# Attention's first steps: row logits ahead of v in two pairs of banks, batch 1's rows normalised in the retention, output weights' low part on GpSimd

## The diff under test

The rows of batch 0 are issued ahead of v, and v's two halves are put in steps 0 and 1. For the first eight pairs of batch 0, while banks 2 and 3 hold no transposed logits, the row logits alternate between the two pairs of banks. The statistics and normalised rows of batch 1 are made at the end of the retention. VectorE's first rotation of the last queries goes ahead of the second half of `zl`. The low part of the output weights is subtracted by GpSimd in step 13, not by VectorE in step 10, and its high part is cast in step 12, not 9.

```diff
@@ retention, VectorE, last body
                 for half, m in enumerate(halves):
                     dve.wait_ge(zh_done, b * 2 + 1 + half)
                     nc.vector.tensor_tensor(zl[:, m, :], z[:, m, :], as_f32(zh[:, m, :]), ALU.subtract).then_inc(zl_done, 1)
-                first_take(1, 1)
+                    if half == 0:
+                        first_take(1, 1)
+                second_norm(own)
                 add_output(b)
...
+            def second_norm(own):
+                for t in range(TB):
+                    own.step(nc.vector.bn_stats(out=st[:, t, :], in_=X[:, TB + t, :]))
+                nc.vector.tensor_copy(spare[:, :], st[:, 0, 0:1])
+                for t in range(TB):
+                    last = nc.vector.bn_aggr(out=mv[:, t, :], in_=st[:, t, :])
+                own.step(last)
+                nc.vector.tensor_scalar(var[:, :], mv[:, :, 1], EPS, None, ALU.add).then_inc(var_done, 1)
+                dve.wait_ge(rstd_done, B + 2)
+                dve.wait_ge(tx_done, B + 1)
+                for t in range(TB):
+                    last = nc.vector.tensor_scalar(xn[:, t, :], X[:, TB + t, :], mv[:, t, 0:1], rstd[:, t:t + 1],
+                                                   ALU.subtract, ALU.mult)
+                last.then_inc(xn_done, 1)
@@ retention, GpSimd, last body
-                for n in range(2):
-                    first_sum(1, n)
-                    first_low(1, n)
+                first_sum(1, 0)
+                first_low(1, 0)
+                first_sum(1, 1)
+                root(B + 1)
+                first_low(1, 1)
@@ attention
+        def row_bank(g, p):
+            return 2 * (p % 2) if fresh(g) and p < LAGS else 0
@@ rows
-                pe.wait_ge(mx_done, g * HP + (p + 1))
+                if not (fresh(g) and p < LAGS):
+                    pe.wait_ge(mx_done, g * HP + (p + 1))
+                elif p >= 2:
+                    pe.wait_ge(mx_done, p)
...
-                        last = nc.tensor.matmul(rt[:, e, t * S:(t + 1) * S], qT[r, p, t * P:(t + 1) * P], kT[r, p, :], start=True, stop=True)
+                        last = nc.tensor.matmul(rt[:, row_bank(g, p) + e, t * S:(t + 1) * S], qT[r, p, t * P:(t + 1) * P], kT[r, p, :], start=True, stop=True)
@@ logits
+                if fresh(g) and p == 0:
+                    pe.wait_ge(mx_done, LAGS + 1)
@@ TensorE, body
-                    if isinstance(b, int) and b == 0 and i == 0:
-                        for n in range(2):
-                            use(0, "v", n, (0, 1))
                     for d, p in pairs(i, live, 0):
                         rows(b + d, p)
+                    if isinstance(b, int) and b == 0 and i < 2:
+                        use(0, "v", i, (0, 1))
@@ VectorE, body
-                    if isinstance(b, int) and b == 0 and i == 10:
-                        low_weights()
...
-                        if not fresh(b + d):
+                        if not fresh(b + d) and not second(b + d):
                             statistics(b + d, own)
...
-                            if not fresh(b + d):
+                            if not fresh(b + d) and not second(b + d):
                                 normalize(b + d, t)
@@ ScalarE, body
-                        if i == 9:
+                        if i == 12:
                             act.wait_ge(raw_in, 16)
                             nc.scalar.copy(wh[:, 2, :], raw[:, :]).then_inc(wh_done, 1)
-                        if i == 1:
-                            for n in range(2):
-                                take(0, "v", n)
+                        if i in (1, 2):
+                            take(0, "v", i - 1)
@@ GpSimd, body
+                    if isinstance(b, int) and b == 0 and i == 13:
+                        pool.wait_ge(wh_done, 1)
+                        nc.gpsimd.tensor_tensor(wl[:, 2, :], raw[:, :], as_f32(wh[:, 2, :]), ALU.subtract).then_inc(wl_done, 1)
```

More of the change, by code:

```diff
@@ L78, in __init__ @@
         self.kset = [ac, hi, bs, lo]
+        self.xn = None
         self.chunk_in = [nc.alloc_semaphore("b_chunk_in%d" % f) for f in range(4)]
@@ L113, in retention @@
         xn = sb("xn", [P, TB, C])
+        first.xn = xn
         pos, freq = sb("pos", [P, NT, 2]), sb("freq", [P, 2, 4])
@@ L1237, in use @@
                         pe.wait_ge(xn_done, g)
+                    rows_n = first.xn if second(g) else xn
                     for m in range(KT):
-                        last = nc.tensor.transpose(out[:, m * P:(m + 1) * P], xn[:, n, m * P:(m + 1) * P], ident[:, :])
+                        last = nc.tensor.transpose(out[:, m * P:(m + 1) * P], rows_n[:, n, m * P:(m + 1) * P], ident[:, :])
                 elif what == "k":
@@ L1366, in maximum @@
                 nc.vector.tensor_reduce(out=mx[:, :, 2 * p:2 * p + 2].rearrange("p t e -> p e t"),
-                                        in_=rt[:, 0:2, :].rearrange("p e (t s) -> p e t s", s=S), op=ALU.max, axis=AX.X).then_inc(mx_done, 1)
+                                        in_=rt[:, row_bank(g, p):row_bank(g, p) + 2, :].rearrange("p e (t s) -> p e t s", s=S), op=ALU.max, axis=AX.X).then_inc(mx_done, 1)
             def negate(g, k, own):
@@ L1465, in lead_low @@
                                         as_f32(lead.xh[0][:, :, at]), ALU.subtract).then_inc(lead.xl_done, 1)
-            def low_weights():
-                dve.wait_ge(wh_done, 1)
-                nc.vector.tensor_tensor(wl[:, 2, :], raw[:, :], as_f32(wh[:, 2, :]), ALU.subtract).then_inc(wl_done, 1)
             dve.sem_inc(mx_done, 1)
+            for done in (var_done, rstd_done, xn_done):
+                dve.sem_inc(done, 1)
             bodies(dve, body)
```

## The program it belongs to

```python
x = x + retention(layernorm(x))                    # 8 heads of 64
h = layernorm(x)
q = (h @ Wq).reshape(b, n, 32, 16)
k, v = split(ctx @ Wkv)                            # 32 heads of 16
q, k = axial_rope(q, pos), axial_rope(k, pos)
logits = einsum("bqhd,bkhd->bhqk", q, k) / sqrt(16)
w = softmax(logits)
x = x + einsum("bhqk,bkhd->bqhd", w, v).reshape(b, n, 512) @ Wout + bout
x = x + moe(layernorm(x))
```

## Where the time went without the edit

| | |
|---|---|
| median of 3 runs | 1384.25 us (1378.92 to 1385.75) |
| the profiled execution | 1384.43 us, its span 1382.6 us |
| PE (TensorE) busy | 1325.1 us, 96% of the span |
| VectorE, ScalarE, GpSimd busy | 821.8, 486.8, 517.0 us |
| the row logits' wait for the maxima, whole span (waits of `rows`) | 39.2 us, 66 times |
| the transposed logits' wait for maxima by DMA, whole span | 6.1 us, 2 times |

### Profiler output for the unedited kernel

One profiled execution on the slowest core, in us unless ns is written; L12 is line 12 of the kernel. 1 busy time (PEld: TensorE's weight loads), 2 busy tenths in 40 slices (PEclk: granted clock), 3 DMA queues, 4 the chain that ended last, 5 costly groups with the idle time before them and its releaser, 6 DMA issues. The chain is left out here.

```text
span 1382.6 us, 24123 instructions
## 1 busy us (share of the span) xinstructions
PE 1325.1 (96%) x8442; PEld 1067.7 (77%) x8442; DVE 821.8 (59%) x1495; ACT 486.8 (35%) x764; POOL 517.0 (37%) x370
## 2 busy tenths in 40 slices
PE   7999999998799999999889999999999999999998
PEld 5777788876666777677458788888888898899987
DVE  6766667788788888888643556555531222222238
ACT  4222333334366565665556111111101232232321
POOL 1122222235543344344042008541133686565065
PEclk9999999999899999999899999999999999999999
DMA  7993000002755555456300003240010544443257
GB/s 258 321 322 111 0 0 0 0 9 85 203 169 154 166 161 146 138 167 176 101 3 22 23 24 143 86 149 23 23 39 0 191 141 142 142 162 121 77 183 243
DMA packets 85035, 159.83 MB, mean 116 GB/s; under 512 B 8576, under 2 KB 61952, under 8 KB 81536
## 3 DMA queue, kind: packets, MB, share of 16 engines
q1 hardware_dynamic: 78688, 124.19, 28.6%
q0 software_dynamic: 6272, 34.61, 6.9%
HBM read 109.22 MB, written 69.47 MB: 129 GB/s over the span
## 5 line engine op out<-in xcount | busy, mean ns | idle before, releaser
L1526 ACT ACTIVATE b_pf<-b_rt,b_zero 128x1024 f32<-128x1024 f32 x128 | 142.9, 1116 | 120.8 <-PE b_rt L1197 120.4
L1366 DVE TENSOR_REDUCE b_mx<-b_rt 128x4 f32<-128x1024 f32 x128 | 156.3, 1221 | 36.1 <-PE b_rt L1185 35.6
L2071 DVE SCALAR_TENSOR_TENSOR residual<-c_yp,c_shared,residual 128x512 f32<-128x512 f32 x128 | 92.3, 745 | 104.8 <-PE c_yp L43 100.7
L41 PE MATMUL c_fc<-c_xh,c_w 128*128 128x512 f32 x352 | 137.7, 391 | 0.0
L43 PE MATMUL c_fc<-c_xh,c_w 128*128 128x512 f32 x352 | 137.1, 389 | 0.0
L42 PE MATMUL c_fc<-c_xl,c_w 128*128 128x512 f32 x352 | 137.0, 389 | 0.0
L2236 ACT ACTIVATE c_s<-c_fc 128x512 f32<-128x512 f32 x44 | 26.3, 598 | 227.9 <-PE c_fc L43 216.8
L41 PE MATMUL c_fc<-c_ring,c_xTl 128*128 x312 | 105.3, 338 | 1.1 <-DVE c_xTl L2076 0.7
L2085 DVE TENSOR_TENSOR c_hTl<-c_eh,c_hTh 128x384 fp32r<-128x384 f32 x39 | 21.8, 558 | 136.8 <-ACT c_hTh L2260 136.8
L43 PE MATMUL c_fc<-c_ring,c_xTh 128*128 x312 | 100.5, 322 | 0.0
L42 PE MATMUL c_fc<-c_ring,c_xTh 128*128 x312 | 100.5, 322 | 0.0
(11 more groups left out here) (418 smaller groups left out, 3482.3 us busy)
## 6 DMA issues: line engine op xcount, KB each, us to landing
weights_b<-b_pack SPq DMA_DIRECT2D x128, 200.0 KB
c_eraw<-in_c_we POOLq DMA_DIRECT2D x8, 2176.0 KB, 9.9
b_pack<-b_hi SPq DMA_DIRECT2D x56, 256.0 KB, 2.5
c_rows_in<-in_b_ctx SPq DMA_DIRECT2D x39, 256.0 KB, 9.7
c_rows_out<-in_b_ctx SPq DMA_DIRECT2D x39, 256.0 KB, 10.0
c_xe<-c_rows_in SPq DMA_DIRECT2D x39, 256.0 KB
c_rows_out<-c_ye SPq DMA_DIRECT2D x39, 256.0 KB
c_wraw<-in_c_ws SPq DMA_DIRECT2D x11, 768.0 KB, 4.2
```

Of the source, the lines that this page charges most:

```text
L41: nc.tensor.matmul(out, ll, rh, start=start, stop=False)
L1366: nc.vector.tensor_reduce(out=mx[:, :, 2 * p:2 * p + 2].rearrange("p t e -> p e t"), in_=rt[:, 0:2, :].rearrange("p e (t s) -> p e t s", s ...
L1526: nc.scalar.activation(pf[:, s:s + 2, :], rt[:, 2:4, :], ACT.Exp, scale=XD ** -0.5, bias=zero[:, :]).then_inc(e_done, 1)
L2071: nc.vector.scalar_tensor_tensor(out=X[:, t, :], in0=yp[:, (n * 4 + k) % 3, :], scalar=shared[:, t:t + 1], in1=X[:, t, :], op0=ALU.mult, o ...
```

## Timing with the edit

Change in run time: -0.26%.

| | before | after |
|---|---|---|
| median of 20 runs | 1383.08 us (1378.92 to 1388.98) | 1379.03 us (1376.05 to 1383.35) |
| ratio of the runs | | 0.9974, 95% interval 0.9966 to 0.9983 |
| the profiled execution | 1384.43 us, span 1382.6 us | 1381.56 us, span 1379.7 us |

The change makes the kernel 0.26% faster: 4.05 us by the medians, 3.6 us by the ratio (0.0026 of 1383). The forecast was 7 us. The two profiled executions differ by 2.9 us in span; single executions of one kernel differ by up to 10 us, so the traces show the mechanism and the medians its size. The forecast was counted from 1384.25 us, the median of three runs; the median of 20 runs of the same kernel is 1383.08 us.

The account below looks back on a forecast made before the run. TensorE, busy 96% of the span, was taken as the bound. Idle time 4 us, retention's end 1, after 380 us 1 and a third of the clock's 3 made about 7: 1377.2 us from 1384.25, 8 in 10 for 1371 to 1382.

Parts of the forecast that it names:

- Row logits start about 3 us earlier: Attention's start: batch 0's rows, issued right behind the barrier instead of at 353.34 us, start about 3 us earlier.
- TensorE's idle time of 6.3 us falls by two thirds, 4 us: Stretches from 352 to 380 us: about two thirds of TensorE's 6.3 us of idle time goes, 4 us.
- Batch 1's normalisation leaves VectorE's path for its hole in the retention: Batch 1's statistics and normalisations, nearly 4 us, leave VectorE's path for its 5.51 us hole at the retention's end.
- The subtraction of 2.60 us leaves VectorE: In the attention, a 2.60 us subtraction leaves VectorE's path for GpSimd, busy 5.1 of 8 us there.
- 1 us from the end of the retention: Retention's end: another 1 us won; the earlier rotation frees the output's second bank about 1 us earlier.
- A third of the clock's 3 us: From 356 to 364 us: denser work keeping the clock up wins up to 3 us, of which a third is counted.
- 1 us after 380 us, and nothing gives it back: Behind 380 us: 1 us more is won, and nothing later gives the gain back, since TensorE stays nearly full.
- The way to the other side, the maxima's DMA queueing behind loads: Earlier maxima's DMA queues behind key and weight loads, transposed logits start later: 1387 us, held unlikely; slower by over 0.5%: 0.05.

Follow-up runs that it names:

- the second trace: The changed kernel run again with no edit, timed against the kernel before: 1379.94 us (12 runs), ratio 0.9979, interval 0.9964 to 0.9993.

## Looking back

### Why the direction was right and the size nearly twice too large

The main cause: the change does take waits and work off the attention's first steps (the first row logits begin 3.3 us earlier, and a subtraction of 2.60 us leaves VectorE), but over half of the early start ran into a lock between VectorE and GpSimd: VectorE's two short operations that negate the first maxima took 2.4 us instead of 0.34, and TensorE waited 2.48 us for them. The kernel became 0.26% faster (ratio 0.9974, interval 0.9966 to 0.9983), 4 us instead of the 7 us forecast. With GpSimd's bias additions moved seven steps later, and nothing else, it took 1377.56 us, below the kernel before by 6.9 us by the ratio (0.995, interval 0.993 to 0.9969) and by 5.6 us by the medians. That this comes near the forecast's 7 us is in part luck, as other terms of its sum miss below. The lock is seen in both traces of the changed kernel and gone with the additions moved; its price in the time is less sure, since the two intervals overlap, and with batch 1's normalisation put back and the lock still in the trace the ratio was 0.9953.

Point by point:

- **Row logits start about 3 us earlier.** Right: 3.3 us (353.34 to 350.00), 0.58 us of it from the barrier. With v first and one pair of banks again the kernel took 1381.85 us, 0.9989 of before, so this part carries about half of the gain as far as overlapping intervals allow.
- **TensorE's idle time of 6.3 us falls by two thirds, 4 us.** This term was too large. It fell by 2.5 us, to 3.8 us, and 2.48 us of what was left was one new wait. The first negation of the maxima, two VectorE operations on 16 columns, took 1.24 and 1.18 us instead of 0.17 and 0.17, because it now came while GpSimd added the output bias (358.62 to 361.10 us). Those additions start when their DMA lands, whatever TensorE does. Before the change the negation came at 361.57, just behind them. The lead of 2.92 us that VectorE's maxima had at step 3 was 1.27 us at step 4. With the additions moved away the negation took 0.35 us, and TensorE could transpose the negated maxima 1.9 us earlier.
- **Batch 1's normalisation leaves VectorE's path for its hole in the retention.** It does fit into the hole, but its worth was assumed from VectorE being busy 25 of 28 us. With it put back into the attention the kernel took 1378.48 us (0.9953, interval 0.9934 to 0.9972), no slower than the changed one. Why it brings nothing is not settled; its one trace shows the negation held by the same additions.
- **The subtraction of 2.60 us leaves VectorE.** Right in direction: put back, the kernel took 1381.91 us (0.9988, interval 0.9972 to 1.0005), about 2 us slower, with an interval that overlaps the changed kernel's.
- **1 us from the end of the retention.** The engines did end 2.5 us earlier, but the attention began only 0.58 us earlier. In the changed kernel the barrier opens 0.5 us after SyncE has issued its last loads of packed keys, 3.4 us for four of them. I had not looked at SyncE. With these loads behind the barrier (v first and the bias moved as well) the barrier came 0.7 us sooner, but the second part of the packed keys landed 1.4 us later, the moved additions held up the second negation, and the kernel took 1380.11 us (0.9981), worse than with the bias moved alone (0.995).
- **A third of the clock's 3 us.** Not in the two traces: TensorE's granted clock was at its lower level of 1.2 GHz in other places, but for as long; length times the missing clock, from 340 to 380 us, was 6.8 us before and 6.8 us after. Over all runs there is some: the mean granted clock is 0.9876 in 46 runs of the kernel before and 0.9897 in 32 of the changed one, 2.8 us less of missing clock in the whole kernel. In the changed kernel's trace a fall to 0.50 follows the wait of 2.5 us at once, and another comes at 371.7 us. In the one trace with the bias moved both are missing and the loss is 3.4 us; but with the loads behind the barrier and the bias moved it was 9.9 us. So it is likely but not shown that the slow matmuls right behind the wait belong to the lock's price; for the second fall even that is open.
- **1 us after 380 us, and nothing gives it back.** Wrong in the trace: at step 16 the rows of batch 1 waited 0.65 us for their packed keys, and the lead sank from 1.14 to 0.68 us.
- **The way to the other side, the maxima's DMA queueing behind loads.** It was not seen; TensorE's waits for that DMA sum to 0.2 us between 350 and 400 us.

What stays open: the exact worth of each part. The intervals of these runs are 0.17 to 0.4% wide, and the edited kernels differ from the changed one by 0.1 to 0.25%. Where the 4 us lie is open too: in the two traces the changed kernel leads by only 0.65 to 0.7 us through most of the attention. The mean clock of the runs goes nearly with their times: 0.9917 with the bias moved, 0.9904 with the normalisation put back, 0.9888 with the subtraction put back, 0.9880 with the loads behind the barrier and 0.9875 with the row logits as before. How much of each part's worth comes by way of the clock, rather than by waits saved, no run separates. How often the negation loses the race is open as well: it lost in both traces of the changed kernel and won in the one of the kernel with the subtraction put back, where the attention started 1.6 us later and its first matmuls ran at the full clock.

### What to carry to other kernels

When a stage starts earlier, look at what does not move with it: an operation that starts when its DMA lands stays where it is, and the accelerated chain may run into it. Moving that operation is no cure by itself: seven steps later it missed the next negation in one trace and held it for 1.19 us in another. Give short VectorE operations on the critical path a stretch in which GpSimd is quiet, and read a VectorE operation that takes seven times its usual time as a wait. At a barrier, count the engine that only issues DMAs too; moving its loads behind the barrier pays only if the first user of them can wait.

### What the runs showed of the hardware that was not expected

- The wait for GpSimd doesn't show as idle time before the VectorE operation but as its duration: 1.24, 1.18, 0.94 and 1.20 us for operations of 0.17 us, each ending with one of GpSimd's additions. It was there before the change, too: 1.21 us at the second negation, beside a subtraction of GpSimd. The idle time shows up at TensorE, put down to VectorE.
- A wait of 2.48 us on TensorE, until 361.18 us, was followed at once by a granted clock of 0.50 until 364.5 us, and one of 2.18 us in the second trace in the same way. Without the wait, in the run with the bias moved, the clock stayed at 1.00 from 356 to 380 us. A wait is not needed for a fall, though: in the run with the loads behind the barrier the clock fell at 356.4 us, ahead of its wait of 2.00 us.
- SyncE needed 1.58 us to issue four loads of 200 KB in one place and 3.1 to 3.4 us for the next four, right behind its stores. In the changed kernel that set when the barrier opened, 0.50 us later.
